# Load order, split statistics and piecewise rounding on GpSimd in a four-stage attention and FFN kernel

## What was changed

The loads are reordered: the first batch of x comes ahead of W_o and the rest of x behind W_qr; the tables are loaded in three parts instead of two, the cosine and sine tables behind W_qr and the rest of the iota table last. DVE takes the statistics of the first batch's two tiles ahead of the key rotation, normalises that batch at once, and takes the other six tiles' statistics after the first `rotate`. GpSimd does the first inverse root and the negated copies of W_qr ahead of the sixteen indirect loads, and the other inverse roots after them. The masks, the scaling and the rounding of the weights are issued as one instruction for each row block (256 columns; for the down matrix the mask 704, the rest 352), where each was one instruction for the whole matrix (2048 or 1408 columns). The step `max(f, 0) * 2` becomes two steps, `max(min(f, 1e30), 0)` and `* 2`.

```diff
--- before.py
+++ after.py
@@ -313,7 +313,7 @@
 
         @block.sync
         def _(sp):
-            first = at["cossin"][0]
+            first, mid = at["cossin"][0], at["iota"][0] + SK
             sp.dma_start(cst[:, 0:first], const_d[:, 0:first]).then_inc(on("cst_in"), 16)
             sp.dma_start(ctx_sb[:, :, :], ctx_d.rearrange("(k p) d -> p k d", p=P)).then_inc(on("ctx_in"), 16)
             for a in range(2):
@@ -324,14 +324,17 @@
             sp.dma_start(wuq, wuq_d).then_inc(on("wuq_in"), 16)
             sp.dma_start(wukv[0:KVC, :], wuk_d).then_inc(on("wukv_in"), 16)
             sp.dma_start(wukv[KVC:2 * KVC, :], wuv_d).then_inc(on("wukv_in"), 16)
-            sp.dma_start(cst[:, first:NC], const_d[:, first:NC]).then_inc(on("tables_in"), 16)
-            sp.dma_start(x[:, 0:NT, :], x_d.rearrange("(n p) d -> p n d", p=P)).then_inc(on("x_in"), 16)
-            sp.dma_start(seg, seg_d.rearrange("(n p) -> p n", p=P), allow_slow_non_contiguous=True).then_inc(on("seg_in"), 16)
+            xv = x_d.rearrange("(n p) d -> p n d", p=P)
+            sp.dma_start(x[:, 0:TB, :], xv[:, 0:TB, :]).then_inc(on("x_in"), 16)
             sp.dma_start(wo, wo_d.rearrange("(h p) n -> p h n", p=P)).then_inc(on("wo_in"), 16)
             sp.dma_start(wdq, wdq_d.rearrange("(k p) c -> p k c", p=P)).then_inc(on("wq_in"), 16)
             sp.dma_start(wqr[:, :, 0, :], wqr_d.rearrange("c (r n) -> c r n", r=H // 2)).then_inc(on("wq_in"), 16)
+            sp.dma_start(cst[:, first:mid], const_d[:, first:mid]).then_inc(on("tables_in"), 16)
+            sp.dma_start(seg, seg_d.rearrange("(n p) -> p n", p=P), allow_slow_non_contiguous=True).then_inc(on("seg_in"), 16)
+            sp.dma_start(x[:, TB:NT, :], xv[:, TB:NT, :]).then_inc(on("xs_rest"), 16)
             sp.dma_start(raw_dn[:, :].rearrange("p (k i) -> p k i", k=KD), fd_d.rearrange("(k p) i -> p k i", p=P)).then_inc(on("fd_in"), 16)
             sp.dma_start(ctx64[:, :, :], ctx_d.rearrange("(b s) d -> s b d", b=B)).then_inc(on("late_in"), 16)
+            sp.dma_start(cst[:, mid:NC], const_d[:, mid:NC]).then_inc(on("iota_in"), 16)
 
             for name in ("a_PTp", "a_op", "a_x", "b_gs", "b_qTp", "b_t", "b_tTp", "b_tb",
                          "b_yp", "d_acc", "d_kept", "d_posp", "d_shTp", "d_shd", "e_add", "e_h", "e_mid",
@@ -402,23 +405,26 @@
             po.dma_start(didx[:, :], dni_d.rearrange("(j p) -> p j", p=C1), allow_slow_non_contiguous=True).then_inc(on("didx_in"), 16)
             po.wait_ge(on("didx_in"), 16)
 
+            po.wait_ge(on("cst_in"), 16)
+            po.wait_ge(on("p_set"), 4)
+
+            po.wait_ge(on("ve0"), 1)
+            po.tensor_tensor(rstd[:, 0:TB], ve[:, 0:TB], c("mhalf"), ALU.pow).then_inc(on("rstd0"), 1)
+
+            po.wait_ge(on("wq_in"), 32)
+            half = wqr.rearrange("p r a (h i n) -> p r a h i n", h=2, i=2)
+            for h in range(2):
+                po.tensor_scalar(half[:, :, 1, h, 0, :], half[:, :, 0, h, 1, :], -1.0, 1.0, ALU.mult, ALU.mult).then_inc(on("wqr2"), 1)
+                po.tensor_copy(half[:, :, 1, h, 1, :], half[:, :, 0, h, 0, :]).then_inc(on("wqr2"), 1)
+
             for m, w in enumerate((fg_d, fu_d)):
                 for j in range(J1):
                     po.indirect_dma_start(mats[m][3][0:C1, j * D:(j + 1) * D], None, w,
                                           bass.IndirectOffsetOnAxis(ap=didx[:, j:j + 1], axis=0)
                                           ).then_inc(on(f"rows_in{m}"), 16)
-            po.wait_ge(on("cst_in"), 16)
-            po.wait_ge(on("p_set"), 4)
-
-            po.wait_ge(on("ve0"), 1)
-            for b in range(B + 1):
+            po.wait_ge(on("ve0"), 2)
+            for b in range(1, B + 1):
                 po.tensor_tensor(rstd[:, b * TB:(b + 1) * TB], ve[:, b * TB:(b + 1) * TB], c("mhalf"), ALU.pow).then_inc(on("rstd0"), 1)
-
-            po.wait_ge(on("wq_in"), 32)
-            half = wqr.rearrange("p r a (h i n) -> p r a h i n", h=2, i=2)
-            for h in range(2):
-                po.tensor_scalar(half[:, :, 1, h, 0, :], half[:, :, 0, h, 1, :], -1.0, 1.0, ALU.mult, ALU.mult).then_inc(on("wqr2"), 1)
-                po.tensor_copy(half[:, :, 1, h, 1, :], half[:, :, 0, h, 0, :]).then_inc(on("wqr2"), 1)
 
             ch = Chain(po, on("p_step"))
             link = ch.link
@@ -426,25 +432,34 @@
             for m, (parts, rows, width, w2, _) in enumerate(mats):
                 po.wait_ge(on("fd_in") if m == 2 else on(f"rows_in{m}"), 16 if m == 2 else 16 * J1)
                 used = (dn_used if m == 2 else up_used)[0:parts, :]
-                w = w2[0:parts, :].rearrange("p (j d) -> p j d", j=rows)
-                po.tensor_tensor(w, w, used.unsqueeze(1).broadcast_to([parts, rows, width]), ALU.mult).then_inc(on("grid_w"), 1)
+                for j in range(rows):
+                    w = w2[0:parts, j * width:(j + 1) * width]
+                    ins = po.tensor_tensor(w, w, used, ALU.mult)
+                ins.then_inc(on("grid_w"), 1)
             for m, (parts, rows, width, w2, q) in enumerate(mats):
 
                 po.wait_ge(on("grid_s"), m + 1)
-                w = w2[0:parts, :].rearrange("p (j d) -> p j d", j=rows)
-                link(po.tensor_tensor(w, w, wtmp[0:parts, m, 1, 0:rows].unsqueeze(2).broadcast_to([parts, rows, width]), ALU.mult))
-
-                g, f = mag[0:parts, 0:rows * width], w2[0:parts, :]
+                cut = width if m < 2 else width // 2
+                pieces = [(j, i, i + cut) for j in range(rows) for i in range(j * width, (j + 1) * width, cut)]
+
+                def each(op):
+                    for j, lo, hi in pieces:
+                        ins = op(j, mag[0:parts, lo:hi], w2[0:parts, lo:hi], q[0:parts, lo:hi])
+                    return ins
+
+                link(each(lambda j, g, f, o: po.tensor_tensor(
+                    f, f, wtmp[0:parts, m, 1, j:j + 1].broadcast_to([parts, cut]), ALU.mult)))
                 if m:
                     po.wait_ge(on("grid_q"), m)
-                link(po.tensor_scalar(g, f, 0.0, 2.0, ALU.max, ALU.mult))
-                link(po.tensor_tensor(g, g, f, ALU.subtract))
-                link(po.tensor_scalar(g, g, RND, 1.0, ALU.mult, ALU.mult))
-                link(po.tensor_scalar(g, g, RND * RND, SUB, ALU.min, ALU.max))
-                link(po.tensor_tensor(f, f, g, ALU.add))
+                link(each(lambda j, g, f, o: po.tensor_scalar(g, f, 1e30, 0.0, ALU.min, ALU.max)))
+                link(each(lambda j, g, f, o: po.tensor_scalar(g, g, 2.0, 1.0, ALU.mult, ALU.mult)))
+                link(each(lambda j, g, f, o: po.tensor_tensor(g, g, f, ALU.subtract)))
+                link(each(lambda j, g, f, o: po.tensor_scalar(g, g, RND, 1.0, ALU.mult, ALU.mult)))
+                link(each(lambda j, g, f, o: po.tensor_scalar(g, g, RND * RND, SUB, ALU.min, ALU.max)))
+                link(each(lambda j, g, f, o: po.tensor_tensor(f, f, g, ALU.add)))
                 if m:
                     po.wait_ge(on("w_ev"), LAST_JOB)
-                po.tensor_tensor(q[0:parts, 0:rows * width], f, g, ALU.subtract).then_inc(on("grid_q"), 1)
+                each(lambda j, g, f, o: po.tensor_tensor(o, f, g, ALU.subtract)).then_inc(on("grid_q"), 1)
 
             def inverse_root(b, s):
                 po.wait_ge(on(f"ve{s}"), b + 1)
@@ -1222,6 +1237,20 @@
             ts(cnt_1b[:, 0:KD], cnt_u[:, :], 1.0, None, ALU.min)
             v.tensor_copy(cnt_1b[0:C1, KD:KD + J1], cnt_1[:, :]).then_inc(on("cnt"), 1)
 
+            def first_stats(lo, hi):
+                for n in range(lo, hi):
+                    ins = v.bn_stats(st6[:, n, :], x[:, n, :])
+                link(ins)
+                for n in range(lo, hi):
+                    ins = v.bn_aggr(mv[:, n, :], st6[:, n, :])
+                link(ins)
+                ts(ve[:, lo:hi], mv[:, lo:hi, 1:2].squeeze(2), EPS, None, ALU.add).then_inc(on("ve0"), 1)
+
+            v.wait_ge(on("x_in"), 16)
+            v.wait_ge(on("p_set"), 6)
+            first_stats(0, TB)
+            v.wait_ge(on("rstd0"), 1)
+            normalise(0, 0, "a_xn")
             v.wait_ge(on("p_set"), 6)
             v.wait_ge(on("w_ev"), 3)
             v.wait_ge(on("tables_in"), 16)
@@ -1234,15 +1263,6 @@
                 ins = tt(KR[h, :, 64 * a:64 * a + 64], kab[h, 0], kab[h, 1], ALU.add)
             link(ins)
 
-            v.wait_ge(on("x_in"), 16)
-            for n in range(NT):
-                ins = v.bn_stats(st6[:, n, :], x[:, n, :])
-            link(ins)
-            for n in range(NT):
-                ins = v.bn_aggr(mv[:, n, :], st6[:, n, :])
-            link(ins)
-            ts(ve[:, 0:NT], mv[:, 0:NT, 1:2].squeeze(2), EPS, None, ALU.add).then_inc(on("ve0"), 1)
-
             v.wait_ge(on("seg_in"), 16)
             link(v.tensor_copy(segf, seg))
             far = sc[:, 0].rearrange("p (a n) s -> p a n s", a=2)[:, 0]
@@ -1251,8 +1271,6 @@
             link(ts(seg_bias, far, 0.0, NEG, ALU.is_gt, ALU.mult))
```

(5 more changed lines are left out.)

## What the kernel has to compute

```python
x = x + _L0_xattn_ref(_layernorm(x), ctx, seg_id, W_kvc, W_dq, W_uq, W_qr, W_uk, W_kr, W_uv, W_o)
x = x + _L0_ffn_ref(_layernorm(x), w_gate, w_up, w_down, up_reorder_index, down_reorder_index)
x = x + _L1_xattn_ref(_layernorm(x), ctx, mask)
x = x + _L1_ffn_ref(_layernorm(x), gate_w, w_gate, w_up, w_down, sw_gate, sw_up, sw_down)   # 64 experts

# _L0_xattn_ref: latent attention, H=16 heads, HD=128, KVC=64, QC=96, R=64, 64 keys
kv_c = kv @ W_kvc; q_c = q @ W_dq
q_nope = q_c @ W_uq; q_rope = rope(q_c @ W_qr)
k_nope = kv_c @ W_uk; v = kv_c @ W_uv; k_rope = rope(kv_c @ W_kr)
scores = (q_nope k_nope + q_rope k_rope) * scale, masked to 0 <= seg - key <= 8
out = softmax(scores) v @ W_o

# _L0_ffn_ref: fp8-rounded weights and activations, 704 hidden columns
Wr = W[:, idx]; w_scale = max|Wr| per row / 448; qw = fp8(Wr / w_scale)
y = (qx * scale_x) @ (qw * w_scale).T * scale      # gate, up, then down of silu(g) * u
```

## Where the time went without the edit

| | before |
|---|---|
| median of 3 runs | 510.36 us |
| the profiled execution's own time | 509.81 us |
| span of the profile | 507.8 us |
| busy PE / DVE / ACT / POOL | 375.2 / 326.5 / 148.1 / 169.4 us |
| W_o in SBUF | 40.3 us after the start |
| PE idle before W_o's first product | 4.98 us |
| GpSimd's gathers (16) | 6.5 to 28.5 us |
| GpSimd's masks of the weights | 44.6 to 56.9 us |
| GpSimd's scaling and rounding | 65.9 to 145.5 us |
| mean granted TensorE clock | 0.845 of full speed |

### One profiled run, no edit

The page is one execution under the profiler, slowest core; times in us unless marked ns, Lnnn a source line. Parts: engine busy times, 40 slices in busy tenths (PEclk is TensorE's granted clock), DMA queues, the critical chain, the costliest instruction groups (busy, mean ns, idle before and its releaser), DMA issues.

```text
span 507.8 us, 7234 instructions
## 1 busy us (share of the span) xinstructions
PE 375.2 (74%) x2511; PEld 263.0 (52%) x2511; DVE 326.5 (64%) x657; ACT 148.1 (29%) x276; POOL 169.4 (33%) x131
## 2 busy tenths in 40 slices
PE   4477984691689897844345868899959998777787
PEld 2464652580468686722132656677745555444445
DVE  3950897889876877789899966666652333232233
ACT  2263241100120304535233351244423232223220
POOL 6756489999950000033024001211133111111000
PEclk9997995886799999795656555799998999779899
DMA  7994001100000000059920000000004999999952
GB/s 178 228 277 96 1 0 2 67 0 1 0 0 0 0 1 1 1 164 270 285 56 1 1 0 21 23 21 21 0 21 126 295 310 271 280 260 267 246 146 83
DMA packets 43234, 51.06 MB, mean 101 GB/s; under 512 B 6225, under 2 KB 40945, under 8 KB 42993
## 3 DMA queue, kind: packets, MB, share of 16 engines
q1 hardware_dynamic: 41601, 47.17, 36.9%
q0 software_dynamic: 1616, 3.68, 2.8%
HBM read 48.73 MB, written 2.10 MB: 100 GB/s over the span
## 4 chain that ended last, share of the span: by engine, by line
PE 41%; DVE 23%; SPq 13%; issue 10%; DMA 8%; ACT 4%; DVEq 1%
DMA arena<-in_L_xattn_W_o 5%; PE PS L880 4%; SPq L363 4%; PE PS L839 4%; PE PS L641 4%; SPq L365 4%; PE PS L865 3%; SPq L360 3%; PE PS L628 3%; PE PS L679 2%; PE PS L908 2%; PE PS L685 2%; DVE arena L1269 2%; DMA arena<-in_L_ffn_w_down 2%; DVE arena L1306 2%
## 5 line engine op out<-in xcount | busy, mean ns | idle before, releaser
L880 PE MATMUL PS<-arena 128*128 128x256 bf16 x432 | 56.2, 284 | 0.0
L451 POOL TENSOR_TENSOR rstd<-ve,cst 128x2 f32 (+1 forms) x12 | 9.5, 794 | 133.7 <-DVE ve L1184 133.7
L880 PEld LDWEIGHTS PS<-arena 128*128 128x128 bf16 x432 | 44.1, 102 | 6.6 <-issue 0.4
L494 POOL DMA_INDIRECT arena<-xn_scratch,toki x17 | 18.4, 1080 | 75.5 <-PE PS L890 67.4
L908 PE MATMUL PS<-arena 128*32 128x352 f32 x256 | 27.0, 547 | 16.0 <-issue 9.4
L1549 DVE TENSOR_SCALAR arena<-PS,wslot 128x256 f32<-128x256 f32 x16 | 7.7, 484 | 47.9 <-PE PS L930 47.9
L1265 DVE TENSOR_TENSOR arena<-PS,cst 128x512 f32<-128x512 f32 x32 | 21.8, 690 | 19.4 <-PE PS L628 17.3
L641 PE MATMUL PS<-arena 128*128 (+1 forms) x128 | 32.8, 415 | 0.0
L1269 DVE TENSOR_TENSOR arena<-arena 128x256 f32<-128x256 f32 x32 | 31.2, 985 | 0.0
L628 PE MATMUL PS<-arena 96*128 96x256 f32 x128 | 29.7, 384 | 1.4 <-ACT arena L988 1.4
L948 ACT COPY arena<-PS 128x512 f32<-128x512 f32 (+3 forms) x34 | 18.6, 554 | 36.0 <-PE PS L600 12.9
(11 more groups left out here) (267 smaller groups left out, 875.6 us busy)
## 6 DMA issues: line engine op xcount, KB each, us to landing
arena<-in_L_ffn_w_gate SPq DMA_DIRECT2D x16, 704.0 KB, 9.5
arena<-in_L_ffn_w_up SPq DMA_DIRECT2D x16, 704.0 KB, 11.3
arena<-in_L_ffn_w_down SPq DMA_DIRECT2D x16, 448.0 KB, 10.7
arena<-in_L_ffn_w_down SPq DMA_DIRECT2D x32, 128.0 KB, 10.1
arena<-in_L_xattn_W_o SPq DMA_DIRECT2D x1, 2048.0 KB, 24.8
x<-in_x SPq DMA_DIRECT2D x1, 1024.0 KB, 23.1
xn_scratch<-xnb SPq DMA_DIRECT2D x4, 256.0 KB, 2.1
out<-x SPq DMA_DIRECT2D x4, 256.0 KB, 2.4
```

The lines of the kernel that those rows point to most:

```text
L880: ins = mm(PS[:, n * D:(n + 1) * D], DT[:, u, n * P:(n + 1) * P], ysp[:, u, q, :], start=False, stop=False, skip_group_check=True)
```

## On the chip

The kernel now needs 3.7% less time.

The kernel takes 490.48 us, the median of 4 runs (489.55 to 498.26), beside 510.76 us before on the same chip, also the median of 4; the ratio is 0.9625 with a 95% interval of 0.9526 to 0.9724. The profiled execution's span fell from 507.8 to 488.0 us, 19.8 us.

A forecast was written before the change was run, and what follows sets the result against it. The prediction took a chain of PE and DVE work, held up by GpSimd, to bound the kernel where the change acts. Gains of 18 + 3 = 21 us took 510 to 489 us; it predicted 490 us, range 480 to 502.

The forecast's parts named there:

- 18 us from the loop: Attention's first batches: of 27 us of stall, pieces leave 9 us of waits, so 18 us are gained.
- 3 us from the loads: Ahead of attention: W_o lands earlier, most is handed back, first reduction moves from 83.5 to about 80.5 us, gaining 3 us.
- GpSimd holds DVE up: All-SBUF DVE operations end just after GpSimd's long ones; one-row-block pieces should cut each wait to about half a microsecond.
- 3 us per batch: Attention loop: allowance for waits on GpSimd that remain with pieces, 9 us in all.
- Longer rounding, no wait at the end: GpSimd's rounding: about 90 us plus 10 of contention, ending near 175; last batch needs weights later, so little is lost.
- The opposite case: Pieces contend with DVE, rounding ends near 200 us, last batch waits: about 510 us, 515 with late gathers; within 2% 0.14.

## Afterwards

### Why the time was forecast well, and which steps were not

The main cause of the 20 us is the issue of GpSimd's scaling and rounding in pieces. With that alone in the kernel before (whole masks, no load moved) the kernel took 482.76 us against 509.24 us before, a ratio of 0.9537. With everything else of the change kept and the pieces undone it took 509.57 us against 510.1 us, a ratio of 0.9968 (0.9919 to 1.0016), no measurable difference. That the forecast of 490 us met the 490.48 us measured is in part luck: its sum of 18 us from the loop and 3 us from the loads left out a gain of 9 to 10 us ahead of the loop from the pieces, and a loss of 6 to 7 us there from the rest of the change.

**GpSimd holds DVE up: right.** The prediction read from the trace before that DVE operations with all operands in SBUF end with the GpSimd instruction beside them (8.56 us for two additions of 0.4 us), and that attention's first batch took 52.7 us where an undisturbed one took 27.7. With pieces the same pair took 1.70 us and the first batch 31.7 us; with whole matrices put back they took 8.56 and 53.0 us. The Trainium skill says in "SBUF — State Buffer", section "SBUF: two separate sides", that VectorE and GpSimd share a pair of SBUF ports as an exclusive lock, taken for a whole instruction. The end times of these additions in the traces agree; work read from PSUM kept its 1.2 us per reduction beside GpSimd instructions of 4.5 us. The holds of about 6 us beside short pieces, told at the end, do not agree with a hold of one instruction, and there the measurement decides.

**18 us from the loop: right in size, its reason only half.** The loop went from 110.1 to 92.2 us, 17.9 us; in a second profile of the same changed kernel it took 94.9 us, so the close agreement is in part luck. The prediction put all 27 us that two batches took above an undisturbed one down to holds by GpSimd, and left 3 us per batch for what remains of these holds. Batches of 30.3 us agree with that in number. What it left out is TensorE's granted clock. Busy time by window of the kernel before (start:end, us, busy PE, PEld, DVE, ACT, POOL with counts, clock, DMA share, GB/s), its first three batches:

```profile
83.53:136.21 52.68, 32.68 (x132) 25.03 (x132) 45.73 (x39) 5.09 (x6) 51.76 (x13) 0.79 0.05 17
136.21:165.94 29.73, 27.35 (x134) 21.50 (x135) 20.93 (x40) 5.09 (x6) 10.55 (x6) 0.94 0.00 0
165.94:193.63 27.69, 25.44 (x133) 20.30 (x132) 20.20 (x36) 5.09 (x6) 0.69 (x1) 1.00 0.00 1
```

In the first batch DVE was busy 45.7 us, as it was held, where the undisturbed one needs 20.2; its clock was the lowest too, 0.79. In the second it was busy 20.9 us and hardly held: these 2 us went with a clock of 0.94, and not with GpSimd. The second and third batch of the kernel after, and then of the kernel with pieces alone (masks too, no load moved), show the same:

```profile
113.00:143.30 30.30, 27.25 (x133) 21.61 (x132) 24.15 (x39) 5.09 (x6) 28.92 (x54) 0.94 0.00 0
143.30:173.60 30.30, 27.22 (x133) 21.84 (x134) 22.74 (x37) 5.09 (x6) 29.26 (x41) 0.94 0.00 1
```
```profile
105.40:133.80 28.40, 25.98 (x134) 20.46 (x135) 22.54 (x39) 5.09 (x6) 27.62 (x40) 1.00 0.00 0
133.80:161.90 28.10, 25.43 (x133) 20.24 (x132) 23.18 (x36) 5.09 (x6) 27.62 (x34) 1.00 0.00 1
```

At a granted clock of 1.00 (2.4 GHz throughout) a whole batch beside a busy GpSimd took 0.4 to 0.7 us more than the undisturbed 27.7 us, although DVE was busy 2.3 to 3 us longer; most of its holds were hidden. With pieces in scaling and rounding only, the second batch took 27.7 us at a clock of 1.00, nothing more at all. The batches that held some of the lower level, mean 0.94, were about 2 us longer. A mean of 0.94 over 30.3 us means some 3.6 us at 1.2 GHz, which can cost half of that, 1.8 us, at most (an estimate from these rows). The first batch of the kernel after in its two profiles gives the same direction, with the same program and no more holds:

```profile
81.38:113.04 31.66, 27.53 (x133) 21.18 (x134) 24.55 (x39) 5.09 (x6) 30.48 (x53) 0.95 0.12 28
```
```profile
80.03:113.92 33.89, 30.43 (x134) 23.58 (x135) 23.83 (x39) 5.09 (x6) 32.71 (x56) 0.86 0.11 26
```

So of the 3 us left per batch for holds, under 1 us was holds, and most of the rest went with the clock. Why the clock dipped in those batches and not in the others was not tested.

**3 us from the loads: the step that failed.** It was forecast that the reordered loads bring attention's first reduction from 83.5 to 80.5 us; it came at 81.4. The number nearly holds, the credit does not. The prediction counted the front of the kernel without asking what the pieces alone do there: ahead of the loop, DVE's scales and the first normalisation also sat behind GpSimd's long instructions. In the kernel before (L1333 and L1337 are scale operations, L1193 is the normalisation):

```profile
71.26 5.43 DVE L1333 TENSOR_SCALAR wsc<-wtmp 128x2 f32<-128x2 f32 x1
...
76.92 4.33 DVE L1337 TENSOR_TENSOR wsc<-wsc,cnt 88x8 f32<-88x8 f32 x1
81.18 2.42 DVE L1193 TENSOR_SCALAR xnb<-x,mv,rstd 128x256 f32 x2
```

Pieces alone brought the first reduction to 74.0 us with whole masks and 74.5 us with masks in pieces, 9 to 10 us earlier than before. The rest of the change took 6 to 7 of these back (80.0 and 81.4 us in the two profiles of the changed kernel). So it does not give 3 us but costs: in time, 490.04 us for the whole change against 482.76 us for pieces in scaling and rounding only, on the same chip. Besides the order of loads, statistics and gathers, the two kernels differ in the mask pieces and the two-step maximum. Neither explains the cost alone: with the masks in pieces too and no load moved the kernel took 482.3 us, and the first two-step maximum starts at 79.9 us, when the delay is there.

The traces show how. The earlier W_o does what was forecast: PE's first product with it moved from 40.3 to 34.2 us, and the first rotation ends at 55.2 us where it ended at 63.2. But the gathers moved behind the first inverse root and the copies of W_qr, and GpSimd then waits 8.7 us for statistics that DVE takes behind that rotation. The masks end at 74.9 us instead of 56.9; DVE waits 8.3 us for the first mask, and its first scale operation then takes 6.4 us beside the masks behind it. With whole masks in the same new order that operation took 2.15 us, so order and mask pieces cost together here; whole masks in the new order beside rounding in pieces were not run. With the later inverse roots put behind the masks, the first reduction came at 75.9 us and the kernel took 486.32 us against 510.1 us before. That this order is part of the cost is shown by the trace; by time alone the two are not told apart, the ratios being 0.9567 (0.9483 to 0.965) and, for the change, 0.9625 (0.9526 to 0.9724).

**Longer rounding, no wait at the end: right.** Rounding in pieces was forecast at 100 us with contention, ending near 175; it took 101.5 us and ended at 176.7. The price of a piece was read from a copy with one operand (0.39 us); the pieces with two operands came 0.69 us apart, where whole instructions need 0.56 us per 256 columns, and this surplus is about as large as the one assumed. PE's transposes of these weights followed its scores without a wait on GpSimd. The opposite case that the prediction named, the last batch waiting for the rounding, is real: with pieces alone and the masks in pieces too, PE waited 7.57 us for it. In the changed kernel it does not show, because the last batch starts late enough.

**The old maximum in one step** was no term of the prediction, rightly: its two-step form shortened GpSimd's work (about 4 us instead of 7 on a whole matrix), but with whole matrices the kernel took 509.57 us all the same.

### What to carry to other kernels

When work is put on GpSimd "beside" a DVE that bounds the kernel, look in the trace for small DVE operations whose durations stretch until a GpSimd instruction ends; cutting the GpSimd instructions was worth more here than making them faster, although their total grew by a third (from 79.6 to 105.0 us with scaling and rounding in pieces alone). When a change has several parts, work out what each does alone: here one part's gain hid that another one cost 7 us. A load that arrives earlier is worth nothing if the work moved to make use of it, here the statistics and the gathers, puts a later producer, GpSimd's masks, onto the path.

### What the runs showed of the hardware

Cutting did not always bound the hold. A DVE operation on 88x8 elements, 0.17 us when free, stayed held for 6.39 and 6.38 us in two profiles of the changed kernel, beside masks that GpSimd issued back to back with no wait between them, pieces of 0.72 us and then two of 1.67 us; in the first of these profiles it ended at 74.87 us, and the last of the masks at 74.85 us. An addition in the first rotation of the kernel with masks, scaling and rounding in pieces and no load moved took 6.04 us, 0.41 us when free, beside the same kind of run. These timelines, of DVE and POOL in that kernel, show it:

```profile
51.35 6.04 DVE L1277 TENSOR_TENSOR arena<-arena 128x256 f32<-128x256 f32 x1
```
```profile
48.34 5.50 POOL L431 TENSOR_TENSOR arena<-arena,up_used 88x256 f32<-88x256 f32 x8
53.81 3.29 POOL L431 TENSOR_TENSOR raw_dn<-raw_dn,dn_used 128x704 f32<-128x704 f32 x2
```

Beside the pieces of the rounding in the attention loop DVE got in within 0.9 us, but for one product that took 3.49 us instead of 1.22, in the kernel with pieces in scaling and rounding only. With the later inverse roots behind the masks, two scale operations took 4.42 and 4.81 us, the second beside pieces of the scaling. What decides it was not tested. With whole masks and no load moved an addition in that stretch took 2.59 us at most, so pieces issued back to back were no better there than whole instructions. Nor is every operation within SBUF held: the row maxima of a weight matrix took 2.28 us beside the running masks of the changed kernel, and 2.27 us in the kernel before while GpSimd was idle.
